# Early pads, register reads one at a time and a lin product in row strips, in a fused attention and expert kernel

**Trace summary.** The page is one execution under the profiler, slowest core; times in us unless marked ns, Lnnn a source line. Parts: engine busy times, 40 slices in busy tenths (PEclk is TensorE's granted clock), DMA queues, the critical chain, the costliest instruction groups (busy, mean ns, idle before and its releaser), DMA issues.

```text
span 375.7 us, 8214 instructions
## 1 busy us (share of the span) xinstructions
PE 300.6 (80%) x2242; PEld 253.0 (67%) x2242; DVE 188.9 (50%) x813; ACT 181.5 (48%) x387; POOL 195.4 (52%) x221
## 2 busy tenths in 40 slices
PE   3156997999979983979997996999439699999930
PEld 2023563677846543769987996999429599999920
DVE  2989747786885375487456455222101622222215
ACT  2359789544748620138733652455114355555500
POOL 2544444322267777333777777777713445555530
PEclk9999998699989988798999997999858999999985
DMA  7995000000001126304554558676436986776317
GB/s 230 408 344 151 3 0 3 1 2 0 3 22 35 52 73 178 85 21 118 160 162 129 175 172 173 186 214 193 131 90 231 329 248 211 205 206 202 118 41 298
DMA packets 43322, 52.63 MB, mean 140 GB/s; under 512 B 6510, under 2 KB 27510, under 8 KB 43152
## 3 DMA queue, kind: packets, MB, share of 16 engines
q1 hardware_dynamic: 38736, 43.64, 39.0%
q0 software_dynamic: 4544, 8.47, 6.6%
HBM read 36.14 MB, written 16.86 MB: 141 GB/s over the span
## 4 chain that ended last, share of the span: by engine, by line
PE 57%; DVE 13%; issue 10%; POOL 6%; DMA 6%; ACT 5%; SPq 1%; POOLq 0%; DVEq 0%; ACTq 0%
PE bank L1116 14%; PE bank L1131 14%; PE bank L1069 4%; PE bank L993 4%; PE bank L1057 3%; PE bank L1002 3%; POOL to_experts L517 3%; PE bank L1061 3%; PE bank L1109 2%; POOL from_experts L552 2%; DVE stats L710 2%; DMA v<-from_experts 2%; PE bank L1008 1%; PE bank L1020 1%; PE bank L1084 1%
## 5 line engine op out<-in xcount | busy, mean ns | idle before, releaser
L552 POOL DMA_INDIRECT from_experts<-yb,dest x78 | 77.4, 992 | 64.9 <-DVE yb L863 49.6
L1131 PE MATMUL bank<-w_s,hid 128*128 x624 | 85.4, 281 | 7.8 <-DVE yb L863 5.9
L1116 PE MATMUL bank<-xT,w_b 128*128 128x128 f32 x624 | 86.6, 284 | 2.5 <-issue 1.9
L1131 PEld LDWEIGHTS bank<-w_s,hid 128*128 128x128 f32 x624 | 78.0, 196 | 9.3 <-issue 9.1
L1116 PEld LDWEIGHTS bank<-xT,w_b 128*128 128x128 f32 x624 | 79.7, 200 | 3.1 <-issue 2.1
L863 DVE SCALAR_TENSOR_TENSOR yb<-bank,weight,mod 128x128 f32<-128x128 f32 x78 | 27.3, 350 | 105.2 <-PE bank L1131 103.3
L517 POOL DMA_INDIRECT to_experts<-hx,target x64 | 64.2, 1002 | 24.7 <-issue 19.3
L653 ACT ACTIVATE hid<-bank 128x512 f32<-128x512 f32 x78 | 46.4, 595 | 44.6 <-PE bank L1116 44.5
L647 ACT ACTIVATE xT<-bank,turn_mod 128x128 f32<-128x128 f32 x78 | 35.6, 456 | 42.2 <-PE bank L1109 41.8
L505 POOL TENSOR_TENSOR rstd<-var,half 128x4 f32<-128x4 f32 x24 | 26.1, 1087 | 54.8 <-DVE var L716 54.7
L566 ACT ACTIVATE yn<-y,nmr,rstd 128x128 f32<-128x128 f32 x32 | 13.2, 482 | 38.6 <-POOL nmr L508 38.6
(11 more groups left out here) (156 smaller groups left out, 413.0 us busy)
## 6 DMA issues: line engine op xcount, KB each, us to landing
w_b<-w SPq DMA_DIRECT2D x78, 256.0 KB
xb<-to_experts SPq DMA_DIRECT2D x78, 65.0 KB
...
```

The source lines that it names most:

```text
L552: pool.indirect_dma_start(out=from_experts, out_offset=bass.IndirectOffsetOnAxis(ap=dest[:, k:k + 1], axis=0), in_=yb[:, k, :], in_offset= ...
L1116: last = pe.matmul(p_hid[u % 2][:, P * f:P * f + P], w1_b[u % AHEAD][:, P * f:P * f + P], xT[:, u % 2, :], start=True, stop=True)
L1131: last = pe.matmul(p_y[:, 0:D], hid[:, u % 2, P * f:P * f + P], w2_s[:, bass.ds(e, 1), f, :].rearrange("p e d -> p (e d)"), start=(f == 0) ...
```

**Old kernel.**

- median of 3 runs: 376.87 us (374.84 to 377.57)
- the profiled execution's own time, its span: 377.46 us, 375.7 us
- TensorE matmuls busy: 300.6 us (80%)
- VectorE, ScalarE, GpSimd busy: 188.9, 181.5, 195.4 us
- path that ended last: PE 57%, DVE 13%, issue 10%, POOL 6%, DMA 6%, ACT 5%
- TensorE in 0 to 20 us: 5.00 us busy, granted clock 1.00
- TensorE in 145 to 165 us: 14.11 us busy, granted clock 0.83
- TensorE in 260 to 296 us: 21.48 us busy, granted clock 0.81
- DMA share in 20 to 60 and 60 to 100 us: 0.36 and 0.01

**Computes.**

```python
h = _layernorm(x) * (1 + ca) + sa
x = x + ga * attn(h)                     # groups of 64 tokens; 4 heads of 32 made from one qk
#   quad_out = relu(quad_q @ quad_k.T / 64 + bias)**2 @ v        within a group
#   lin_kv   = lin_k.T @ v / n                                   32 x 256, over a whole batch
#   lin_out  = lin_q @ lin_kv                                    contraction over 32
#   out      = layernorm((silu(h @ Wg.T) * (quad_out + lin_out)) @ Wo.T + bo)
h = _layernorm(x) * (1 + cb) + sb
x = x + gb * ffn(h)                      # 8 experts, the best 2 of each token, capacity C = 1280
for k in range(2):
    pos  = cumsum(onehot(top_i[:, k]))[...] - 1                  # place of the token with its expert
    keep = pos < C
    y    = gelu(expert_in @ w1[e]) @ w2[e]                       # 128 -> 512 -> 128
    out += y[slot] * gate * keep
```

**Patch.** Pads are written to every expert's whole second half of the range before any routing, and no longer at the counted end; GpSimd scatters wait for them. SyncE and TensorE read one register per block, one or two blocks ahead. GpSimd's bounds are registers made once. The heads come in another order (HEADS), so that the lin query lies in partitions 32 to 63 of `qk0T` and 96 to 127 of `headsT`, and the lin product takes 32 rows for each half of the output. The block table has fewer operations. At the start, the small loads go from ScalarE's queue, and ScalarE adds the 1 to the scale. READ is 4 in place of 13; the roots of x go in 5 groups in place of 3. SCHEDULE is new from end to end.

```diff
 def _(sp):                              # sync
+    sp.wait_ge(padded, 2)
+    for b in range(B):
+        for e in range(E):
+            at = e * PITCH + CAP
+            sp.dma_start(to_experts[b][at:at + FILL * P, :].rearrange("(p r) w -> p r w", p=P), pad[:]).then_inc(filled[b], 16)
+        sp.dma_start(to_experts[b][SPARE:SPARE + P, :], pad[:, 0, :]).then_inc(filled[b], 16)
     sp.dma_start(w2_s[:], w_2).then_inc(w2_in, 16)
...
-                if step == "pads":
-                    sp.wait_ge(pads_known, u + 1)
-                    sp.load(pad_regs, pad_row[0:1, u, :])
-                    for e in range(E):
-                        at = sp.snap(pad_regs[e], min_val=0, max_val=SPARE - P)
-                        sp.dma_start(to_experts[u][bass.ds(at, P), :], pad[:]).then_inc(pads_out[u], 16)
...
-                    if j % READ == 0:
-                        sp.load(x_regs, blk_ri[0:1, b, j:j + READ])
                     at = sp.snap(x_regs[j % READ], min_val=0, max_val=SPARE)
                     sp.dma_start(xb[:, k, :], to_experts[b][bass.ds(at, P), :]).then_inc(block_in[k], 16)
+                    if j + 1 < NB:
+                        k = (j + 1) % READ
+                        sp.load(x_regs[k:k + 1], blk_ri[0:1, b, j + 1:j + 2])
 def _(pool):                            # gpsimd
+            last_x = pool.to_reg(SPARE - 1)
+            last_y = pool.to_reg(K * B * N - 1)
...
+                pool.wait_ge(filled[u // UB], 16 * (E + 1))
...
-                        in_=hx[:, T * u + t, :], in_offset=None, bounds_check=SPARE - 1, oob_is_err=False)\
+                        in_=hx[:, T * u + t, :], in_offset=None, bounds_check=last_x, oob_is_err=False)\
 def _(act):                             # scalar
-            act.wait_ge(mod_in, 32)
+            act.dma_start(cT[:], c_t).then_inc(c_in, 16)
+            act.dma_start(wmod_s[:], w_mod).then_inc(mod_in, 16)
...
+            act.wait_ge(c_in, 16)
             act.activation(sc[:], cT[:], ACT.Silu).then_inc(c_silu, 1)
...
-                    act.activation(qk0T[0:QK, u % UB, :], headsT[2 * QK:3 * QK, u % UB, :], ACT.Copy)\
+                    act.activation(qk0T[0:2 * QK, u % UB, :], headsT[2 * QK:4 * QK, u % UB, :], ACT.Copy)\
 def _(pe):                              # tensor
-                    for e in range(EB):
-                        pe.matmul(p_po[e][:, :], lkv[:, b, P * e:P * e + P], headsT[:, u % UB, :], start=True, stop=False)
+                    for e, lin_q, at in ((0, qk0T, slice(QK, 2 * QK)), (1, headsT, slice(3 * QK, 4 * QK))):
+                        pe.matmul(p_po[e][:, :], lkv[at, b, P * e:P * e + P], lin_q[at, u % UB, :], start=True, stop=False)
...
                 elif step == "experts":
                     pe.wait_ge(blocks_ready, u + 1)
-                    for at in (slice(0, 2 * READ), slice(2 * READ, NB)):
-                        pe.load(regs[at], blk_ei[0:1, u, at])
+                    pe.load(regs[0:2], blk_ei[0:1, u, 0:2])
                 elif step == "second":
...
                     last.then_inc(y_done, 1)
+                    if j + 2 < NB:
+                        k = (j + 2) % READ
+                        pe.load(regs[k:k + 1], blk_ei[0:1, b, j + 2:j + 3])
```

More of the change, by code:

```diff
@@ L68 @@
 HU = UT // 2
-READ = 13
-ROOTS = ((0, 1), (1, 4), (4, 8))
+READ = 4
+ROOTS = ((0, 1), (1, 2), (2, 4), (4, 6), (6, 8))
+HEADS = (0, 3, 2, 1)
 def order():
@@ L89 @@
[L89 to L93, removed]
@@ L99 @@
[L99 to L103, removed]
@@ L104 @@
[L104 to L138, removed]
@@ L139 @@
-turn_x.27 first.26 scatter_a.7 scale.24 x_columns.27 load.34 second.25 gelu.26 load_w1.30 load.35 turn_x.28 first.27
-scale.25 x_columns.28 put.24 second.26 gelu.27 load_w1.31 turn_x.29 put.25 first.28 scale.26 x_columns.29 meta.28
-second.27 gelu.28 load_w1.32 put.26 load.36 turn_x.30 first.29 scale.27 x_columns.30 load.37 put.27 second.28 load.38
-gelu.29 load_w1.33 scatter_b.4 turn_x.31 first.30 scale.28 x_columns.31 second.29 gelu.30 load_w1.34 turn_x.32
-first.31 scale.29 x_columns.32 put.28 second.30 gelu.31 load_w1.35 put.29 turn_x.33 first.32 scale.30 x_columns.33
@@ L144 @@
-meta.32 second.31 put.30 gelu.32 load_w1.36 turn_x.34 first.33 scale.31 x_columns.34 scatter_b.5 second.32 gelu.33
-load_w1.37 turn_x.35 first.34 scale.32 x_columns.35 scatter_b.6 second.33 gelu.34 load_w1.38 turn_x.36 first.35
-scale.33 x_columns.36 second.34 meta.36 gelu.35 load_w1.39 scatter_b.7 turn_x.37 first.36 scale.34 x_columns.37
-second.35 gelu.36 turn_x.38 first.37 scale.35 put.31 x_columns.38 load_w1.40 second.36 gelu.37 load_w1.41 put.32
-first.38 scale.36 load.39 put.33 second.37 gelu.38 scale.37 put.34 second.38 put.35 experts.1 load_w1.42 scale.38
@@ L149 @@
-load.40 put.36 load.41 load.42 load.43 put.37 turn_x.39 x_columns.39 load.44 first.39 load.45 put.38 load.46 turn_x.40
-gelu.39 load_w1.43 meta.39 x_columns.40 turn_x.41 first.40 load.47 x_columns.41 second.39 gelu.40 load_w1.44 load.48
-turn_x.42 first.41 scale.39 x_columns.42 put.39 load_y.0 load_y.1 second.40 gelu.41 load_y.2 load_y.3 load_w1.45
-turn_x.43 first.42 scale.40 x_columns.43 meta.43 load.49 put.40 second.41 load.50 gelu.42 load_w1.46 turn_x.44
-first.43 scale.41 x_columns.44 load.51 sum_y.0 put.41 load.52 second.42 gelu.43 load_w1.47 turn_x.45 first.44 scale.42
@@ L154 @@
-x_columns.45 load.53 sum_y.1 put.42 second.43 gelu.44 load_w1.48 store.0 turn_x.46 first.45 scale.43 x_columns.46
-load.54 sum_y.2 put.43 second.44 gelu.45 load_w1.49 store.1 turn_x.47 first.46 store.2 scale.44 x_columns.47 sum_y.3
-put.44 second.45 gelu.46 load_w1.50 turn_x.48 store.3 first.47 scale.45 x_columns.48 put.45 meta.47 second.46 gelu.47
-load.55 turn_x.49 first.48 load_w1.51 scale.46 x_columns.49 put.46 load.56 second.47 gelu.48 load_w1.52 load.57
-turn_x.50 first.49 scale.47 x_columns.50 load.58 put.47 second.48 gelu.49 load_w1.53 turn_x.51 first.50 scale.48
@@ L159 @@
-x_columns.51 put.48 second.49 gelu.50 load_w1.54 turn_x.52 first.51 scale.49 x_columns.52 put.49 meta.51 second.50
-gelu.51 load_w1.55 load.59 turn_x.53 first.52 scale.50 x_columns.53 load.60 put.50 second.51 gelu.52 load_w1.56
-load.61 turn_x.54 first.53 scale.51 x_columns.54 load.62 put.51 second.52 gelu.53 load_w1.57 turn_x.55 first.54
-scale.52 x_columns.55 put.52 second.53 gelu.54 load_w1.58 turn_x.56 first.55 scale.53 x_columns.56 put.53 meta.55
-second.54 gelu.55 load_w1.59 load.63 turn_x.57 first.56 scale.54 x_columns.57 load.64 put.54 second.55 gelu.56
@@ L164 @@
-load_w1.60 load.65 turn_x.58 first.57 scale.55 x_columns.58 load.66 put.55 second.56 gelu.57 load_w1.61 turn_x.59
-first.58 scale.56 x_columns.59 put.56 second.57 gelu.58 load_w1.62 turn_x.60 first.59 scale.57 x_columns.60 put.57
-meta.59 second.58 gelu.59 load.67 turn_x.61 first.60 load_w1.63 scale.58 x_columns.61 put.58 load.68 second.59 gelu.60
-load_w1.64 load.69 turn_x.62 first.61 scale.59 x_columns.62 load.70 put.59 second.60 gelu.61 load_w1.65 turn_x.63
-first.62 scale.60 x_columns.63 put.60 second.61 gelu.62 load_w1.66 turn_x.64 first.63 scale.61 x_columns.64 put.61
@@ L169 @@
-meta.63 second.62 gelu.63 load_w1.67 load.71 turn_x.65 first.64 scale.62 x_columns.65 load.72 put.62 second.63 gelu.64
-load_w1.68 load.73 turn_x.66 first.65 scale.63 x_columns.66 load.74 put.63 second.64 gelu.65 load_w1.69 turn_x.67
-first.66 scale.64 x_columns.67 put.64 second.65 gelu.66 load_w1.70 turn_x.68 first.67 scale.65 x_columns.68 put.65
-meta.67 second.66 gelu.67 load_w1.71 load.75 turn_x.69 first.68 scale.66 x_columns.69 load.76 put.66 second.67 load.77
-gelu.68 load_w1.72 turn_x.70 first.69 scale.67 x_columns.70 put.67 second.68 gelu.69 load_w1.73 turn_x.71 first.70
@@ L174 @@
-scale.68 x_columns.71 put.68 second.69 gelu.70 load_w1.74 turn_x.72 first.71 scale.69 x_columns.72 put.69 meta.71
-second.70 gelu.71 load_w1.75 turn_x.73 first.72 scale.70 x_columns.73 put.70 second.71 gelu.72 load_w1.76 turn_x.74
-first.73 scale.71 x_columns.74 put.71 second.72 gelu.73 load_w1.77 turn_x.75 first.74 scale.72 x_columns.75 put.72
-meta.75 second.73 gelu.74 turn_x.76 first.75 scale.73 x_columns.76 put.73 second.74 gelu.75 turn_x.77 first.76
-scale.74 x_columns.77 put.74 second.75 gelu.76 first.77 scale.75 put.75 second.76 gelu.77 scale.76 put.76 second.77
@@ new lines @@
+root_u.7 project_qk.5 gate_a.4 weigh_y.0 heads.4 silu_qk.5 add_y.0 silu_va.4 project_out.1 rotate.5 heads_out.4
+stats_x2.0 quad_k.4 turn_lin_k.4 norm_u.7 bias_y.1 root_x2.0 scores.3 attend.2 norm_x2.0 square.3 root_y.1 lin_k.4
+turn_h.0 norm_y.1 gated.2 project_b.4 h_columns.0 weigh_y.1 add_y.1 logits.0 gate_b.4 stats_x2.1 silu_vb.4
+project_out.2 choose.0 root_x2.1 turn_z.6 lin_kv.4 lean.0 bias_y.2 norm_x2.1 places.0 attend.3 z_columns.6 sum_lkv.4
+root_y.2 rows.0 turn_h.1 norm_y.2 gated.3 project_a.5 scatter_b.0 h_columns.1 weigh_y.2 add_y.2 logits.1 gate_a.5
@@ new lines @@
+scatter_d.0 stats_x2.2 silu_va.5 project_out.3 choose.1 root_x2.2 project_qk.6 heads.5 silu_qk.6 bias_y.3 scatter_c.0
```

(112 more changed lines are left out.)

201 lines of the change are left out of this document (92 added, 109 removed).

**Forecast.** Bound by TensorE in its expert stage and hand-offs around it, with time to gain in the holes before it; terms sum to 23.7 us, less 5 for overlap and new holes: 358 us, range 347 to 368.

**Outcome.** Faster: a run takes 5.0% less time than it did.

The kernel with the change takes 356.37 us (median of 10 runs, 354.63 to 359.60) against 377.18 us (10 runs of the kernel before). The ratio is 0.950, 95% interval 0.945 to 0.956. The profiled execution took 357.26 us, its span is 355.4 us.

What follows compares the result with a forecast made beforehand.

Steps and rivals of the forecast that it cites:

- SyncE's reads: SyncE's 2.92 us for 13 row numbers, 0.22 us each, become one read; 2.7 us of gain.
- the clock: Stretch after TensorE's second lump of reads ran at granted clock 0.81; a shorter wait gives back about 2 us.
- The first hole: TensorE's wait at 146 us: 3.44 us of issue while reading 39 expert numbers ahead; 3.4 us of gain.
- The second: TensorE's wait at 272 us: 4.63 us of issue while reading a batch's 39 expert numbers; 4.6 us of gain.
- The order: New sequence of steps: no gain of its own; 5 us taken off for holes it makes and overlapping savings.
- The lin product: TensorE's 8 calls, 19.6 us: 32 rows, halves side by side; 9.8 us off TensorE, 7 counted as partly on path.
- The reads between the blocks: TensorE's 74 single reads in the expert stage, exposed where it doesn't run ahead; 16 or 33 us returned.
- The strongest way to a slower kernel: Exposed single reads on TensorE cost 0.22 us each or twice that, ending at about 386 us; slower 0.05.
- GpSimd's bounds in registers: Between GpSimd's scatters: trims some of 0.3 us issue each; a tenth of 19.3 us idle reaches the path, 2 us.
- The table: Block table on VectorE (DVE): loses about seven short operations in a chain, 1 us of gain.
- The start: Kernel's beginning: small loads change queues, 1 us of gain.
- The early pads: 11.7 MB of pad writes run early where DMA idles, and should cost nothing.

**Why the time came out near the forecast, though several of its terms did not.**

**The main cause, shown.** The kernel before let TensorE read all 39 expert numbers of a batch into registers in one go, at two places where this held up its next work. Put back alone in the new kernel, these reads cost 12.1 us (368.4 for 356.4 us); taken out alone in the kernel before, with SyncE's, they gave 8.8 us by the medians (368.8 for 377.6 us) and some 6 us by the ratio (0.984, interval 0.973 to 0.995). Both figures are net of the blocks that single reads make longer, told below. In the trace TensorE's idle time of 6.30 and 9.06 us at the two places went to 0.77 and 1.22 us. The prediction took 3.4 and 4.6 us for them, the parts of "issue" in the chain of waits, 2.7 us for SyncE's reads and 2 us for the clock. The mechanism was right. The first hole was sized right for the reads: with them alone changed, the step behind it starts 3.7 us sooner, and 3.86 us of waiting for VectorE's gating are left, which the new order then removed. The second was sized too low: the whole 9.06 us was reading, at 0.23 us for each of 39 registers. The chain of waits showed only the 4.63 us after the tokens had landed, because it followed the scatters and the loads up to there; these come sooner too once the reads are changed (with the reads alone, the rows of the last scatter land at 261.93 for 267.31 us). The Trainium skill ("Runtime: NRT & Kernel Launch", section "Instruction fetch mechanics") gives about 200 ns for each register that an engine loads, also in bulk, told of loads from HBM. The loads here, from on-chip memory, come near it with 0.22 to 0.23 us.

**The order, shown in sum: a step that failed.** The prediction gave the new order no gain, and took 5 us off for holes of its own and for savings that overlap. With the new code in the old order the kernel takes 364.1 us, so the order is worth about 7.7 us (ratio 0.968, interval 0.955 to 0.981, against 0.950, interval 0.945 to 0.956). One part of it can be read: in the old order TensorE waits 4.03 us at the first hole for VectorE's gating, even with no lump in front of it. In the kernel before, VectorE's table of blocks runs there from 137.12 to 143.40 us, with the gating behind it:

```profile
137.12 0.17 DVE L806 TENSOR_TENSOR cnt<-bank,con 128x16 f32<-128x16 f32 x1
...
143.22 0.18 DVE L839 TENSOR_SCALAR blk_ri<-blk_r 128x39 int32<-128x39 f32 x1
...
144.77 1.29 DVE L758 TENSOR_TENSOR go<-bank,gate 128x512 f32<-128x512 f32 x2
```

After the change the table is made ahead of the attention step whose output is gated, while TensorE still has projections, and VectorE itself waits for TensorE when the gating comes:

```profile
122.06 0.17 DVE L810 TENSOR_TENSOR last_at<-bank,beyond 128x16 f32<-128x16 f32 x1
...
126.19 0.19 DVE L829 TENSOR_SCALAR blk_ri<-blk_r 128x39 int32<-128x39 f32 x1
...
136.56 1.29 DVE L762 TENSOR_TENSOR go<-bank,gate 128x512 f32<-128x512 f32 x2 [5.55 <-PE bank L1054]
```

How the other 4 us of the order fall on its steps wasn't tried.

**The lin product: a step that failed.** The prediction counted 7 us "since only part is on the path", out of 9.8 us off TensorE. Measured, it is worth nothing that shows: with the strips alone the kernel of before went from 376.7 to 374.3 us by medians of all executions (ratio of the undisturbed ones 0.998, interval 0.993 to 1.003), and with the full product put back the new kernel takes 356.9 for 356.4 us. Two things were wrong. The term was too large: a product went from 1.72 to 1.05 us and not to half, and the string of products behind it became 0.1 us longer, which leaves 8 x 0.57 = 4.6 us, an estimate at full clock. And it was counted as on the path because the chain of waits ran through it; but where a shorter product lets TensorE come early, it waits for another engine later (2.75 us for 1.27 us at the norm of the routed tokens). In the traces the 2.0 us by which the strips are still ahead behind this wait are lost at the lower clock: the next 99 matmuls keep TensorE busy for 14.37 us at granted clock 0.78, for 11.16 us at 1.00 with the full product. The Trainium skill ("TensorEngine Tiling (Array Packing)", section "Key Properties") says that a change of tiling mode drains TensorE; that the products behind the strips take 2.05 for 1.95 us agrees with it, but no run here isolates it.

**The reads between the blocks: named as the danger, left out of the sum.** The strongest way to a slower kernel was that each single read is exposed, 16 to 33 us in all. (Its 386 us leaves out the 5 us taken off; from the forecast of 358 us, 33 us end at 391.) The danger came, at about a third of the lower figure: a block of 128 rows in the steady expert stage takes 1.978 for 1.896 us, 0.082 us more, some 6 us if each of about 75 blocks pays it. It comes and goes with the reads (1.98 us with them alone in the kernel of before, 1.896 us with the lump put back), but a second read in each block changes nothing (357.4 us, block 1.980 us). So 0.22 us is not its price, and the prediction's reasoning by the length of a read was wrong, if on the safe side. The time is not lost where the read stands: from there to the next matmul it is 0.89 us as before, and the 0.03 and 0.04 us that can be read are at the two steps behind. By the Trainium skill ("TensorE: Matmul & The Clock Gate", the table at its head) TensorE's queue holds 64 instructions; that a second read is hidden behind queued matmuls fits with it, and what one costs all the same has no explanation here.

**The small terms.** GpSimd's bounds in registers were to bring 2 us, and brought nothing where they were to act: the scatters still have 19.5 us of issue in front of them, 19.3 before, 0.30 us between two. The table was taken at 1 us and is 2 us shorter (from its first operation to the block rows 6.3 us before, 4.3 after). The start was taken at 1 us: TensorE's first transposes come at 16.93 for 19.43 us, 2.5 us earlier. SyncE's read of 13 row numbers is gone from the path, as said: from the last scatter's landing to the first tokens it is 5.1 us before and 2.4 after. The early pads fill the DMA engines from 17 to 60 us (share 1.04), and TensorE reached its first attention product at 59.50 for 66.19 us all the same; whether it would have come sooner without them wasn't tried.

**The sum, and the luck in it.** Predicted 23.7 us less 5, measured 20.8 us. The runs form a chain from the old kernel to the new one, and each step of it can be set beside its terms:

| step | predicted | by medians | by ratios |
|---|---|---|---|
| single reads in place of lumps (377.6 to 368.8 us) | 10.7 + 2 = 12.7 | 8.8 | 6 |
| the rest of the code (368.8 to 364.1 us) | 7 + 2 + 1 + 1 = 11 | 4.7 | 6 |
| the order (364.1 to 356.4 us) | -5, with the overlap | 7.7 | 7 |

The intervals of the two runs between are 1.1 and 1.3% wide to either side, about 4 to 5 us, so the sizes are rough. The code was taken some 10 us too well: the longer blocks stood in no term, and the lin product brought nothing that shows. The order was taken some 12 us too low. That the two nearly cancel, and the total is close, is luck; the gain of the reads is not, as it shows both when they are put back and when they alone are changed. The start and the table fit the size of what the rest of the code gave, which wasn't taken apart further.
